# A routing table from two four-byte fields, with its one-hots and fields all made by VectorE

## The diff under test

The fields become two, the token's number and the whole weight, and `row_hot` and `fields` are float32 in place of fp32r. The rounded weight and its rest are no longer made. The six products of one-hot and field, five on GpSimd (POOL) and one on VectorE, become four on VectorE, two right behind each k's one-hots. The idle product between the two halves of the table goes, and the weight is read from the table with one copy.

```diff
-FIELDS = 3
+FIELDS = 2
...
-        row_hot = sb("row_hot", [P, TOP, TT, P], fp32r)
+        row_hot = sb("row_hot", [P, TOP, TT, P])
...
-        fields = sb("fields", [P, TOP, TT, FIELDS, TPAD], fp32r)
+        fields = sb("fields", [P, TOP, TT, FIELDS, TPAD])
...
-        WARM_TABLE, WARM_BETWEEN, WARM_GATHER = 19, 1, 8
+        WARM_TABLE, WARM_GATHER = 19, 8
...
-            pool.wait_ge(const_made, CONSTS)
-            pool.wait_ge(weights_made, 2)
-            for k in range(TOP):
-                pool.wait_ge(tile_hot_made, k + 1)
-                for f, value in enumerate((token_1[:, :], weight_hi[:, k, :], weight_lo[:, k, :])):
-                    if (k, f) != (TOP - 1, FIELDS - 1):
-                        pool.tensor_tensor(fields[:, k, :, f, :], tile_hot[:, k, :, :], over_tiles(value), ALU.mult).then_inc(fields_made, 1)
...
-            dve.tensor_copy(weight_hi[:, :, :], weight[:, :, :]).then_inc(weights_made, 1)
-            dve.wait_ge(weights_made, 1)
-            dve.tensor_tensor(weight_lo[:, :, :], weight[:, :, :], weight_hi[:, :, :], ALU.subtract).then_inc(weights_made, 1)
...
-            dve.wait_ge(weights_made, 2)
-            dve.wait_ge(tile_hot_made, TOP)
-            dve.tensor_tensor(fields[:, TOP - 1, :, FIELDS - 1, :], tile_hot[:, TOP - 1, :, :],
-                              weight_lo[:, TOP - 1, :].unsqueeze(2).to_broadcast([P, TT, TPAD]), ALU.mult).then_inc(last_field_made, 1)
+                dve.wait_ge(tile_hot_made, k + 1)
+                for f, value in enumerate((token_1[:, :], weight[:, k, :])):
+                    dve.tensor_tensor(fields[:, k, :, f, :], tile_hot[:, k, :, :],
+                                      value.unsqueeze(2).to_broadcast([P, TT, TPAD]), ALU.mult).then_inc(fields_made, 1)
...
-            step(dve.tensor_copy(weight_of[:, :], field(1)))
-            dve.tensor_tensor(weight_of[:, :], weight_of[:, :], field(2), ALU.add).then_inc(table_read, 1)
+            dve.tensor_copy(weight_of[:, :], field(1)).then_inc(table_read, 1)
...
             for k in range(TOP):
-                if k == TOP - 1:
-                    keep_warm(WARM_BETWEEN)
-                    pe.wait_ge(last_field_made, 1)
                 pe.wait_ge(row_hot_made, k + 1)
-                pe.wait_ge(fields_made, FIELDS * (k + 1) - k // (TOP - 1))
+                pe.wait_ge(fields_made, FIELDS * (k + 1))
                 for t in range(TT):
                     ins = pe.matmul(ps_table[:, 0:FIELDS * TPAD], row_hot[:, k, t, :],
                                     fields[:, k, t, :, :].rearrange("p f j -> p (f j)"),
```

More of the change, by code:

```diff
@@ L143, in flamingo_moe @@
         weight = sb("weight", [P, TOP, TT])
-        weight_hi = sb("weight_hi", [P, TOP, TT], fp32r)
-        weight_lo = sb("weight_lo", [P, TOP, TT], fp32r)
         scan = sb("scan", [P, 4, SCAN + TT + 1, E])
@@ L234, in flamingo_moe @@
         scanned, ranks_made = sem("scanned"), sem("ranks_made")
-        weights_made, tile_hot_made, row_hot_made = sem("weights_made"), sem("tile_hot_made"), sem("row_hot_made")
-        fields_made, last_field_made, table_made = sem("fields_made"), sem("last_field_made"), sem("table_made")
+        tile_hot_made, row_hot_made = sem("tile_hot_made"), sem("row_hot_made")
+        fields_made, table_made = sem("fields_made"), sem("table_made")
         expert_made, gather_made, table_read = sem("expert_made"), sem("gather_made"), sem("table_read")
@@ L463, in _ @@
             pool.memset(scan_e[:, :, :], 0.0).then_inc(scan_zeros, 1)
-            def over_tiles(ap):
-                return ap.unsqueeze(2).to_broadcast([P, TT, TPAD])
-            pool.wait_ge(const_made, CONSTS)
-            pool.wait_ge(weights_made, 2)
-            for k in range(TOP):
-                pool.wait_ge(tile_hot_made, k + 1)
-                for f, value in enumerate((token_1[:, :], weight_hi[:, k, :], weight_lo[:, k, :])):
-                    if (k, f) != (TOP - 1, FIELDS - 1):
-                        pool.tensor_tensor(fields[:, k, :, f, :], tile_hot[:, k, :, :], over_tiles(value), ALU.mult).then_inc(fields_made, 1)
             pool.sem_inc(y_free, FREE_YB)
```

## The program it belongs to

```
def _L0_ffn_ref(x, Wg, W1, W2, W3):
    logits = jnp.einsum('bsd,de->bse', x, Wg)
    top_vals, top_idx = jax.lax.top_k(logits, TOP_K)
    probs = jax.nn.softmax(top_vals, axis=-1)
    ...
    for e in range(E):
        u = jnp.einsum('bsd,dh->bsh', x, W1[e])
        v = jnp.einsum('bsd,dh->bsh', x, W2[e])
        h = u * jax.nn.sigmoid(u) * v
        y = jnp.einsum('bsh,hd->bsd', h, W3[e])
        out = out + y * weights[..., e][..., None]
    return out
...
x = x + jnp.tanh(g_xattn[0]) * _L0_xattn_ref(_layernorm(x), ctx_1024, ctx_1024, mask, Wq, Wk, Wv)
x = x + jnp.tanh(g_ffn[0]) * _L0_ffn_ref(_layernorm(x), Wg, W1, W2, W3)
```

## The kernel as it stood

| what | value |
|---|---|
| median of 3 runs | 503.17 us (502.57 to 504.63) |
| the profiled execution | 504.41 us |
| its span in the trace | 502.7 us |
| TensorE busy | 471.1 us (94%) |
| VectorE busy | 280.8 us (56%) |
| mean granted TensorE clock | 0.977 |

### One profiled run, no edit

The page is one execution under the profiler, slowest core; times in us unless marked ns, Lnnn a source line. Parts: engine busy times, 40 slices in busy tenths (PEclk is TensorE's granted clock), DMA queues, the critical chain, the costliest instruction groups (busy, mean ns, idle before and its releaser), DMA issues.

```text
span 502.7 us, 9535 instructions
## 1 busy us (share of the span) xinstructions
PE 471.1 (94%) x2722; PEld 321.4 (64%) x2723; DVE 280.8 (56%) x934; ACT 232.2 (46%) x522; POOL 156.4 (31%) x153
## 2 busy tenths in 40 slices
PE   6999999999999999878699999999999999999980
PEld 5766777777777776657575656666565666656560
DVE  5489989898989898966803222333322233332230
ACT  2489888888888889821002222222222222222220
POOL 5111212121212120100830444444444444444422
PEclk9999999999999999999779999999999999999996
DMA  5957474748474744110010223322222332222321
GB/s 159 317 188 217 149 240 150 235 151 230 156 225 161 199 167 148 43 34 10 0 52 1 43 42 47 49 51 42 42 42 42 48 51 47 42 42 42 43 31 21
DMA packets 36582, 50.23 MB, mean 100 GB/s; under 512 B 3920, under 2 KB 22992, under 8 KB 36560
## 3 DMA queue, kind: packets, MB, share of 16 engines
q1 hardware_dynamic: 29024, 39.60, 24.3%
q0 software_dynamic: 7536, 10.36, 12.9%
HBM read 23.73 MB, written 9.44 MB: 66 GB/s over the span
## 4 chain that ended last, share of the span: by engine, by line
PE 81%; DVE 7%; DMA 4%; issue 3%; ACT 2%; POOL 2%; POOLq 0%; DVEq 0%; SPq 0%; ACTq 0%
PE bank L1119 26%; PE bank L1135 12%; PE bank L982 10%; PE bank L912 6%; PE bank L996 5%; PE bank L969 5%; PE bank L1128 3%; PE bank L950 3%; PE bank L900 2%; DMA out_rows<-y,scatter_row 2%; PE bank L1109 2%; PE bank L1014 2%; DVE probs L668 2%; PE bank L1029 1%; PE bank L906 1%
## 5 line engine op out<-in xcount | busy, mean ns | idle before, releaser
L1119 PE MATMUL bank<-w_sb,rowsT 128*128 x312 | 147.3, 595 | 0.8 <-ACT rowsT L585 0.7
L520 ACT ACTIVATE probs<-probs,neg_max 128x256 f32<-128x256 f32 x256 | 113.7, 503 | 5.8 <-DVE neg_max L668 5.3
L863 DVE TENSOR_TENSOR hid<-bank,sig 128x512 f32<-128x512 f32 x39 | 27.0, 692 | 147.6 <-ACT sig L577 147.6
L458 POOL DMA_INDIRECT out_rows<-y,scatter_row x39 | 61.8, 1585 | 128.6 <-DVE y L870 119.8
L668 DVE CUSTOM_DVE_ANT_0 probs<-bank,penalty 128x256 f32<-128x256 f32 x256 | 95.4, 419 | 9.9 <-PE bank L969 6.1
L585 ACT ACTIVATE rowsT<-bank 128x256 f32<-128x256 f32 x39 | 15.0, 384 | 156.5 <-PE bank L1109 156.5
L1119 PEld LDWEIGHTS bank<-w_sb,rowsT 128*128 128x128 f32 x312 | 55.5, 190 | 43.2 <-issue 41.7
L982 PE MATMUL bank<-ident,probs 128*128 128x128 f32 x512 | 78.6, 278 | 0.0
L1135 PE MATMUL bank<-w_sb,hidT 128*128 x312 | 73.7, 380 | 0.9 <-ACT hidT L581 0.9
L982 PEld LDWEIGHTS bank<-ident,probs 128*128 128x128 f32 x512 | 59.0, 142 | 17.1 <-issue 9.9
L1135 PEld LDWEIGHTS bank<-w_sb,hidT 128*128 128x128 f32 x312 | 56.4, 190 | 7.7 <-issue 1.6
(11 more groups left out here) (133 smaller groups left out, 483.9 us busy)
## 6 DMA issues: line engine op xcount, KB each, us to landing
w_sb<-in_L_ffn_W SPq DMA_DIRECT2D x24, 512.0 KB, 6.4
k_stack<-k_parts SPq DMA_DIRECT2D x32, 256.0 KB, 2.4
q_stack<-q_parts SPq DMA_DIRECT2D x32, 256.0 KB, 2.5
c_in<-in_ctx SPq DMA_DIRECT2D x8, 256.0 KB, 5.9
x_in<-in_x SPq DMA_DIRECT2D x8, 256.0 KB, 2.8
out_rows<-x_res SPq DMA_DIRECT2D x8, 256.0 KB, 2.2
xn_rows<-xn_b SPq DMA_DIRECT2D x8, 256.0 KB, 2.1
mask_in<-in_mask_BxS_ik SPq DMA_DIRECT2D x8, 128.0 KB, 4.2
```

The lines of the kernel that those rows point to most:

```text
L458: pool.indirect_dma_start(out=out, out_offset=bass.IndirectOffsetOnAxis(ap=scatter_row[:, j:j + 1], axis=0), in_=y[j % 2][:, :], in_offset ...
L520: ins = act.activation(probs[:, n % NSM, t, :], probs[:, n % NSM, t, :], ACT.Exp, bias=neg_max[:, n % NSM, t:t + 1], scale=-1.0)
L1119: ins = pe.matmul(dst[par][:, :], rowsT[:, par, k * P:(k + 1) * P], w[:, bass.ds(e * (KC * H) + k * H, H)], start=k == 0, stop=k == KC - 1)
```

## Expected

The serial chain between attention and experts, paced by GpSimd, was taken as the bound. The table 5.0 us sooner and 1.4 us behind it sum to 6.4 us less: 496.8 us, range 495.3 to 501.0.

## Timing with the edit

The edit saved 1.4% of the run time.

The changed kernel took 497.74 us (median of 4 runs, 497.07 to 498.29), the kernel before 503.9 us on the same chip (502.57 to 504.92). The ratio is 0.9858, with a 95% interval of 0.9831 to 0.9885: 1.4% faster. The profiled execution took 497.67 us, with a span of 495.9 us (502.7 before) and a mean granted clock of 0.993 (0.977 before).

What follows compares the result with a forecast made beforehand.

Steps and rivals of the forecast that it cites:

- VectorE's turn: Between attention and experts: per k, VectorE needs 4.4 us for one-hots and fields with GpSimd silent, starting 0.4 us earlier.
- The first half starts without a gap: Routing table in TensorE: halves run 242.2 to 245.8 and 246.0 to 249.7 us, against an end at 254.69; 5.0 us gained.
- Behind the table 1.4 us more: After the table: 16 idle records take 3.5 us, not 5.47; the gather then decides at about 3.5 to 4 us.
- GpSimd sets the pace before: Ahead of the table: GpSimd's third field ends at 246.64 us, idle products at 242.22; TensorE idles 4.6 us, its clock halves.
- The doubled records are dearer: Table products in TensorE: 32 float32 records per half in place of 16, 3.6 us a half at full clock.
- The strongest way to the other side: Table's short products don't hold the clock, table ends near 255.5 us, kernel takes 504 us; chance of slower overall 0.04.

## Review

### Why the prediction was right

It said 496.8 us, within 495.3 to 501.0; 497.74 us were measured, against 503.9 before. It counted 6.4 us down from the 503.17 known then, and the gain measured is 6.2. Distances below are counted from the start of the first scan step on VectorE, which opens the routing, since the traces reach it at slightly different times. The table is made in two halves, one for each of a token's two experts. Idle products are matrix products whose result nobody reads. "First row" is the first gathered row in TensorE, behind which the kernels are the same.

The main cause: TensorE no longer runs out of work for long ahead of and within the routing table, so its granted clock stays at 1.00 (2.4 GHz) where it was 0.50 (1.2 GHz) through the whole table. Keeping the clock alone, with 11 more idle products ahead of the unchanged table, brought the first row 4.3 us forward out of 6.3 (500.12 us). Taking it away from the changed kernel, with 13 idle products fewer, gave all of the gain back (503.96 us, measured once). The other 2.0 us are what is left between the kernel with the clock kept and the changed one (24.00 against 21.99 us to the first row): the fields are ready sooner.

- **VectorE's turn, 4.4 us for each half, and 0.4 us less ahead of it.** This held: 4.42 us from one tile one-hot to the next (236.58 to 241.00 us), and the last step of the slots began 5.35 us after the start of the scan against 5.67, 0.3 us sooner.
- **The first half starts without a gap, the second near 246.0 us, each takes 3.6 us at full clock, the table ends near 249.7.** Measured: 241.53 and 245.63, 3.69 and 3.77 us, and 249.40. By distance from the start of the scan the table is read 4.75 us sooner; 5.0 were forecast.
- **Behind the table 1.4 us more, and there the gather of the first rows decides.** This held too. The time from the end of the table to the first row went from 5.11 to 3.59 us, 1.5 us less. Before, 16 records of idle products at the lower clock held the row: the gather, which lands 2.9 us after its issue, had landed near 258.1 us, and the weight load for the row came at 259.58, right behind the last of the idle products' loads. After, the idle products' last load ends at 252.50 us, the gather lands near 252.8 and the row's load starts at 252.96. The chain of waits names the idle products instead, by a modelled end at 252.90 us, so the two are nearly tied. But in each of the four kernels in which the clock stayed up the row's load began 0.39 to 0.47 us after the last idle one and 3.0 us after the gather's issue; in each of the four in which it fell there was no such gap, and 3.3 to 5.0 us had passed since the issue.
- **GpSimd sets the pace before the change, and with it silent TensorE never stops.** As a reading of the trace before, this held: GpSimd's third field ended at 246.64 us and released the first half at 246.78. As the reason for the gain it is the step that missed. With two fields and GpSimd put back to work the kernel still took 498.32 us. GpSimd's products are slow (1.84 to 3.30 us, where VectorE's take 0.82 when it works alone), but two fields for each half are few enough. With the products on VectorE and three fields kept it took 500.89 us, as TensorE then waited 2.69 us between the halves and lost its clock; with 6 more idle products in that wait the same kernel took 498.26 us and had its first row at 22.01 us, as the changed one (21.99). What counts is that TensorE's pause stays short, and each of the two parts shortens it: by the traces, the smaller table alone brings 5.3 us and the move alone 3.8, and both together 6.3, not 9.1.
- **The doubled records are dearer.** The size was right (3.6 us a half forecast, 3.69 and 3.77 measured), but they are a cost in one half only. In the first half they cost nothing, since the second half isn't ready sooner, and they fill the time in which TensorE would otherwise wait. With fp32r in place of float32, and so half the records, the pause grew from 0.41 to 2.24 us, the clock fell, and the kernel took 498.05 us and not the 495.9 expected of fewer records. In the second half they do cost: 3.77 us, where 16 records took 1.97 at full clock. A table in fp32r with idle products in the pause might win these 1.8 us (an estimate from the two rows); it was not run, and it would round the weight.
- **The strongest way to the other side, 504 us if the table's short products don't hold the clock.** Its condition was wrong: they held it for the table's 7.9 us. Its price was about what a lost clock costs (503.96 us), though in that run the clock fell in a pause ahead of the table and not in its products.

GpSimd and VectorE slow each other when both are at work: with GpSimd's products put back into the changed kernel, VectorE's second row one-hot took 3.34 us and its second tile one-hot 1.88, against 2.28 and 0.82 in the changed kernel; the first row one-hot kept its 2.28 us, and there GpSimd's product took 3.17. The Trainium skill, "GPSIMD Engine Reference", section "Key points", says that GpSimd shares its SBUF interfaces with VectorE and contends with instructions of two SBUF inputs; these tensor_tensor rows agree. That the shared interface is the cause was not isolated here.

### What to carry to other kernels

Before counting what a serial stretch costs, look at TensorE's granted clock in it: here two thirds of the gain was the clock, and twice the records took as long as before. Where TensorE waits for another engine in the middle of a chain, give it idle products that last about as long as the wait (11 more of them ahead of the unchanged table gave 3.75 us for one changed number), and count them again after every change that makes the real work shorter, since a faster step can open the pause that loses the clock. Idle products that stand ahead of real work are a cost once the clock has fallen: before the change they held the first row for about 1.5 us after its gather had landed. When two parts of a change relieve the same wait, measure each alone: their gains don't add.

### What the runs showed of the hardware that was not expected

- **Pauses and the clock.** After pauses of TensorE of 0.41, 0.60, 0.81 and 0.98 us ahead of or within the table the clock stayed at 1.00, also after one of 1.52 us in the kernel before, ahead of the counts. In those of 2.69, 4.56 and 5.14 us it fell, and just behind one of 2.24 us. With the pause of 2.24 us the fall came only after TensorE was at work again: the window from 243.0 to 245.2 us, which is the pause, shows 1.00, and the next one, from 245.2 to 248.0, 0.64. All these are single traces.
- **The table's products held the clock but did not bring it back.** The same products of 80 columns ran for 7.9 us at 1.00 in the changed kernel, and for 13.9 us back to back at 0.50 after the pause of 5.14 us. There the first window with a higher clock, 256.0 to 257.0 us (0.82), lies in the idle products of 256 columns behind the table. In the kernel before, too, 7.9 us of table passed at 0.50. But the idle products did not bring it back at once either: with fp32r in the changed kernel they ran at 0.50 from 248.0 to 252.5 us. What decides the return was not isolated.
- **Narrow products took the same time whatever their width.** At full clock a record of the table took about 0.11 to 0.13 us, with 80 columns in float32 (3.69 us for 32), 80 in fp32r (2.06 for 16) and 120 in fp32r (1.97 for 16), and 0.11 us with 8 columns in the router. At half clock it was 0.217 us with 80 columns in float32 (13.91 for 64). So the width of the table, three fields or two, didn't show in TensorE's time.
